# Two roundings moved from ScalarE to GpSimd, and a new order of TensorE's work at the head of a two-layer graph kernel

**Profile.** One profiled execution on the slowest core, in us unless ns is written; L12 is line 12 of the kernel. 1 busy time (PEld: TensorE's weight loads), 2 busy tenths in 40 slices (PEclk: granted clock), 3 DMA queues, 4 the chain that ended last, 5 costly groups with the idle time before them and its releaser, 6 DMA issues.

```text
span 71.9 us, 1598 instructions; the slowest of 8 cores (71.2 to 71.9 us)
## 1 busy us (share of the span) xinstructions
PE 65.2 (91%) x567; PEld 52.3 (73%) x567; DVE 53.5 (74%) x175; ACT 35.4 (49%) x84; POOL 19.4 (27%) x35
## 2 busy tenths in 40 slices
PE   3999599999999999999999999999999999999400
PEld 2658599888888888678686756767378888899300
DVE  1055598999899999989999996330314999989950
ACT  5260866999752699964367265532421031311110
POOL 5030560061936148289445060300000000000000
PEclk9999999999999999999999999999999999999995
DMA  0799999999999950030033211521000000024322
GB/s 0 266 173 262 291 296 296 347 337 342 367 285 340 354 70 0 14 73 0 0 73 69 57 29 37 109 47 26 0 0 0 0 9 0 0 109 187 146 73 73
DMA packets 7095, 9.27 MB, mean 129 GB/s; under 512 B 4656, under 2 KB 4912, under 8 KB 6960
## 3 DMA queue, kind: packets, MB, share of 16 engines
q1 hardware_dynamic: 6544, 9.05, 41.6%
q10 hardware_dynamic: 544, 0.13, 2.0%
HBM read 7.08 MB, written 1.05 MB: 113 GB/s over the span
## 4 chain that ended last, share of the span: by engine, by line
PE 79%; DMA 8%; DVE 6%; issue 1%; SPq 1%; POOL 1%; ACT 0%; DVEq 0%
PE agg_ps L337 9%; PE agg_ps L349 9%; PE agg_ps L343 9%; DMA xt_in<-xt 8%; PE agg_ps L315 5%; PE uz_ps L403 5%; PE uz_ps L404 5%; PE uz_ps L410 5%; PE tr_ps L246 4%; PE agg_ps L372 4%; PE agg_ps L370 4%; PE agg_ps L371 4%; PE tr_ps L370 3%; PE sum_ps L372 2%; PE uz_ps L246 2%; PE tr_ps L371 2%
## 5 line engine op out<-in xcount | busy, mean ns | idle before, releaser
L203 POOL TENSOR_SCALAR adj_h<-adj_in,scale 128x1024 f16<-128x1024 f32 x8 | 10.2, 1277 | 11.4 <-DVE scale L731 11.4
L620 ACT ACTIVATE std<-moments,eps 128x1 f32<-128x1 f32 x16 | 4.7, 292 | 15.1 <-DVE moments L774 14.9
L747 DVE SCALAR_TENSOR_TENSOR adj_l<-adj_in,scale,adj_h 128x1024 f16<-128x1024 f32 x8 | 10.9, 1358 | 0.0
L349 PE MATMUL agg_ps<-y_h,adj_l 128*128 128x257 f16 x56 | 8.7, 273 | 0.0
L337 PE MATMUL agg_ps<-y_h,adj_h 128*128 128x257 f16 x56 | 8.5, 273 | 0.0
L343 PE MATMUL agg_ps<-y_l,adj_h 128*128 128x256 f16 x56 | 8.4, 272 | 0.0
L577 ACT ACTIVATE adj_l<-adj_in 128x1025 bf16<-128x1025 f32 x8 | 8.4, 1046 | 0.0
L811 DVE SCALAR_TENSOR_TENSOR z_l<-uz_ps,z_h 128x256 f16<-128x256 f32 x8 | 3.4, 424 | 6.4 <-ACT z_h L635 6.3
L208 POOL TENSOR_SCALAR x<-pre,less_mean,rstd 128x256 f32<-128x256 f32 x8 | 5.4, 676 | 8.8 <-DVE rstd L793 6.8
L875 DVE TENSOR_TENSOR xt_rest<-xt_in,xt_r 128x512 fp32r<-128x512 f32 x4 | 3.1, 765 | 5.0 <-POOL xt_r L212 3.3
L370 PE MATMUL agg_ps<-z_h,adj_h 128*128 128x256 f16 x24 | 6.5, 273 | 0.0
(11 more groups left out here) (132 smaller groups left out, 163.8 us busy)
## 6 DMA issues: line engine op xcount, KB each, us to landing
adj_in<-adjt SPq DMA_DIRECT2D x8, 512.0 KB, 11.7
xt_in<-xt SPq DMA_DIRECT2D x4, 256.0 KB, 5.7
x_in<-x SPq DMA_DIRECT2D x1, 1024.0 KB, 15.0
w_in<-w SPq DMA_DIRECT2D x1, 512.0 KB, 11.6
out<-res SPq DMA_DIRECT2D x1, 512.0 KB, 2.7
k_in<-k SPq DMA_DIRECT2D x1, 256.0 KB, 3.0
out<-res SPq DMA_DIRECT2D x1, 256.0 KB, 2.5
out<-res SPq DMA_DIRECT2D x2, 128.0 KB, 2.0
```

What stands on the lines that cost most here:

```text
L203: nc.gpsimd.tensor_scalar(adj_h[:, i], adj_in[:, i, 0:N], col(scale, i), 1.0, ALU.mult, ALU.mult).then_inc(adjh_ready, 1)
L349: last = nc.tensor.matmul(agg_ps[i % 3][:, 0:F + 1], adj_block(adj_l, i, k), y_h[:, k, 0:F + 1], start=False, stop=(k == T - 1))
L747: nc.vector.scalar_tensor_tensor(adj_l[:, i, 0:N], adj_in[:, i, 0:N], col(scale, i), adj_h[:, i], ALU.mult, ALU.subtract).then_inc(adjl_re ...
```

**Starting point.**

| what | before |
|---|---|
| time, median of 3 runs | 74.24 us |
| time of the profiled execution | 73.7 us |
| its span, first to last instruction, slowest core | 71.9 us (cores: 71.2 to 71.9) |
| TensorE matmul busy | 65.2 us (91%) |
| VectorE busy | 53.5 us (74%) |
| ScalarE busy | 35.4 us (49%) |
| GpSimd busy | 19.4 us (27%) |
| granted TensorE clock | 0.987 to 1.000 by core |
| chain that ended last | PE 79%, DMA 8%, DVE 6% |

**Reference program.**

```python
# layer 0
t = einsum('bnm,bmf->bnf', a, x)
out = relu(einsum('bnf,fd->bnd', t, kernel))
mask = (sum(x != 0, axis=-1, keepdims=True) > 0)
x = layernorm(x + out * mask)
# layer 1
deg = sum(adj, axis=-1, keepdims=True)
agg = einsum('bij,bjf->bif', adj, x) / maximum(deg, 1e-6)
out = relu(einsum('bnf,of->bno', concatenate([x, agg], axis=2), W))
x = layernorm(x + out)
```

**Patch.** GpSimd makes y's high parts of the pairs 2 and 3, in front of its rounding of adj's tile 1; ScalarE keeps the pairs 0 and 1. Each pair has its own semaphore for that. On TensorE three blocks of tile 0 rather than two stand ahead of the sums for the masks (`sum_rows`) and the first sum over adj (`sum_magnitudes(1)`), and all eight blocks of tile 0 now precede tile 1.

```diff
-        y_done, yh_ready, yl_ready = sem("y_done"), sem("yh_ready"), sem("yl_ready")
+        y_done, yh_ready, yl_ready = sem("y_done"), sems("yh_ready", PIECES), sem("yl_ready")
...
+            def y_high(p):
+                pool.wait_ge(ys_ready, 1)
+                pool.wait_ge(yf_ready[p], 1)
+                nc.gpsimd.tensor_scalar(y_h[:, pair(p), 0:F], y[:, pair(p), 0:F], y_s[:], 1.0, ALU.mult, ALU.mult).then_inc(yh_ready[p], 1)
+
...
             xt_round(2)
             xt_round(3)
+            y_high(2)
+            y_high(3)
             adj_high(1)
...
                     if i == 1 and k % PER == 0:
-                        pe.wait_ge(yh_ready, k // PER + 1)
+                        pe.wait_ge(yh_ready[k // PER], 1)
...
-            aggregate_plain(0, 2)
+            aggregate_plain(0, 3)
             sum_rows(0)
...
             sum_magnitudes(1)
-            aggregate_plain(2, 6)
+            aggregate_plain(3, 8)
             high_y_high(1, 0, 4)
-            aggregate_plain(6, 8)
             sum_magnitudes(2)
...
             y_high(0)
             y_high(1)
             abs_adj(1)
-            y_high(2)
-            y_high(3)
             x_scaled(1)
...
             def y_low(p):
-                dve.wait_ge(yh_ready, p + 1)
+                dve.wait_ge(yh_ready[p], 1)
```

More of the change, by code:

```diff
@@ L592, in y_high @@
                 act.wait_ge(yf_ready[p], 1)
-                nc.scalar.activation(y_h[:, pair(p), 0:F], y[:, pair(p), 0:F], ACT.Copy, scale=y_s[:]).then_inc(yh_ready, 1)
+                nc.scalar.activation(y_h[:, pair(p), 0:F], y[:, pair(p), 0:F], ACT.Copy, scale=y_s[:]).then_inc(yh_ready[p], 1)
             def relu_first():
```

**Outcome.** New time over old: 1.0057, so slower.

The changed kernel takes 74.8 us (median of 21 executions, 74.2 to 77.71); the kernel before, timed beside it 21 times, takes 74.43 us. The ratio is 1.0057, with a 95% interval of 1.0033 to 1.0081: slower by 0.42 us (0.25 to 0.60).

The account below looks back on a forecast made before the run. The prediction took TensorE as the limit from 12 to 20 us, without pauses. Its terms, +0.3 and -0.05 us, gave 74.5 us against 74.24, with 8 in 10 between 74.0 and 75.0.

Parts of the forecast that it names:

- a block of tile 0 ahead of the first sum over adj delays the scales of adj: TensorE, before the first sum: one added block of 0.44 us moves the sum from 14.02 to 14.46 us, then VectorE's queue.
- POOL's roundings: POOL's two roundings of y: up to 1.1 us each, ending before the first scale, with no cost in the sum.
- TensorE has no pauses, so the change can only add some.: TensorE, 12 to 20 us: busy throughout with all its work staying, so the change costs what new pauses it makes.
- The pause of 0.3 us ahead of tile 2, which nothing gives back.: TensorE, tile 2's first weights at 18.90 us: POOL's rounding ends near 19.2 rather than 18.8, a lasting pause of about 0.3 us.
- The 0.05 us taken off for one change between fp32 and fp16 matmuls less.: TensorE's order: one switch between fp32 and fp16 matmuls fewer, entered in the sum as -0.05 us.
- The rival for the other side, 74.0 us: Tile 1's high part of adj gains 0.6 us to spare; near 74.0 us if untraced cores paused there; no separate chance given.

**Why the prediction was right in its number and wrong in its cause.**

It forecast 74.5 us against 74.24, slower by 0.3 us, and put the whole of it on one mechanism: a block of tile 0 ahead of the first sum over adj delays the scales of adj, and TensorE pauses ahead of tile 2. The kernel became slower by 0.42 us (ratio 1.0057, 1.0033 to 1.0081). That the number came close is luck: the pause was offset, and a cost that the prediction had at nothing took its place. The main cause is that POOL's program became longer by two instructions and their four waits, and that costs 0.26 us outside the span of first to last instruction. The time of an execution less its longest core's span is 1.80 us in the kernel before and 2.06 us in the changed one. It is 2.06 us in the kernel before with a single spare rounding and its two waits added on POOL, and 1.81 us in the changed kernel with four small memsets moved from POOL to VectorE.

**POOL's roundings were priced at nothing.** This is the step that failed. The prediction said that they take up to 1.1 us each and end before the first scale, so they cost nothing. Within the span that is right: they took 0.69 us each, on all eight cores POOL then still waited 0.35 to 1.37 us for the scale, and with POOL's roundings kept and TensorE's order put back the spans of the eight cores averaged 72.04 us against 72.03. But that same kernel's time lay 2.07 us above its longest span, not 1.80. The profile's chain can't show such a cost, as it ends with the last instruction.

**"TensorE has no pauses, so the change can only add some."** The traced core had none, but it was the slowest core of an execution that took 73.7 us where the median of 21 is 74.43. The other cores of the same trace had them: on cores 2, 3, 5 and 6 the first sum's weights came 0.2 to 0.6 us late, as adj's tile 1 had not landed in time. Core 6 has the longest:

```profile
13.52 0.10 PEld L303 LDWEIGHTS sum_ps<-mag,down 128*128 128x128 bf16 x1 [0.48 <-ACT adj_l L577]
```

Five kernels were profiled with two blocks ahead of that sum. In them 27 of 40 cores were late by over 0.05 us, 0.28 us on average over all 40, and between 0.17 and 0.40 by kernel. A third block, moved there, runs in that time.

**The pause of 0.3 us ahead of tile 2, which nothing gives back.** Place and size were right: 4.73 to 4.75 us from the first sum to tile 2's first weights on all cores, where 4.45 would be without a pause. It begins a little earlier than said, at the third sum, which waits for the second scale from VectorE. But it was mostly given back, by the block of 0.44 us that now runs while the load is awaited: an estimate from the lateness of those 40 cores, with at most 0.44 us counted for each, is 0.22 us. With TensorE's order changed alone the kernel took 74.41 us against 74.40 (ratio 0.9979, 0.9940 to 1.0018). With a fourth block ahead of the sum it became a cost: the pause grew to 0.7 us and the mean span to 72.35 us. That the load's lateness is what offsets the pause is argued from these waits; no run made the load earlier.

**The 0.05 us taken off for one change between fp32 and fp16 matmuls less.** No run shows this term. With two blocks of tile 0 ahead of the first sum and the other six in one run behind it, rather than four and then two, the way from that sum to tile 2 took 4.88 to 4.89 us on the six cores that waited for nothing in between, against 4.89 to 4.90 in the kernel before: 0.01 us or so.

**The rival for the other side, 74.0 us**, rested on pauses of other cores. They exist, though ahead of the sum and not at tile 1's high part as it said, where no core of that trace paused, and they do no more than offset the new pause.

What remains: 0.26 us outside the span lie at the lower end of the measured 0.25 to 0.60 us. The plain averages of the times differ by less than the ratio says, 74.73 against 74.41 us, so by 0.32 us. The longest span grew by 0.07 us on average (72.67 against 72.59, each with a standard error of 0.06 to 0.08), which is not clear of noise. Whether the order costs a tenth of a microsecond is open.

**What to carry to other kernels.**

Subtract the longest core's span from the time of every execution, for both kernels, before looking for a cause in the trace. Here that number holds within 0.07 us of its mean while the times scatter by more than 1 us, and it told in a dozen executions which part of the change costs. Compare spans only between executions timed together: for the kernel before they averaged 72.03 us beside the first group of kernels and 71.5 to 71.7 us beside the later ones, on other chips. And before writing "this engine has no pauses", look at all eight cores, and compare the profiled execution's time with the median: a wait for a load is there on some cores and not on others.

**What the runs showed of the hardware that had not been expected.**

The time outside the span has a step in the length of POOL's program. With 33 and 35 profiled instructions on POOL it was 1.78 to 1.81 us in six sets of executions, and with 36 and 37 it was 2.05 to 2.07 us in seven. Three more semaphores, two fewer instructions on ScalarE and the order on TensorE changed nothing in it, and neither did four more instructions on VectorE, in the kernel with 33 on POOL. Whether other engines' programs have such a step at some length is open.

What makes the step is open, as no record lies in that time. The Trainium skill, "Runtime: NRT & Kernel Launch", section "Instruction fetch mechanics", says that an engine's instructions are refilled in blocks of 16 KiB (256 instructions). The same section calls the cost of crossing such a boundary mostly hidden. A boundary of that kind would be one way to a step, no more than a guess: no run here shows a fetch in that time, and POOL's profiled instructions are far fewer than 256, though waits, branches and what the runtime adds are not counted in them.

Loads that the diff doesn't touch land at times that differ by core and execution. Where ScalarE waited for adj's tile 1, its pass over it began between 12.32 and 12.77 us in the profiled execution of before (four cores), and between 12.49 and 13.55 us in that of the changed kernel (seven cores). There the core with the earliest pass had the shortest span, 71.4 us, and the others had 72.2 to 73.2 us, while the mean span of all executions moved by 0.02 us with the change.
